# Attention mask added by a TensorE product; four other moves between engines

## What was changed

- `mask_eye`, a bf16 identity, is made once; each score product is followed by a product of it with `mask_add`, into the same bank. GpSimd no longer adds the mask, and VectorE waits for the bias load alone.
- GpSimd adds `bo` to the input in the first group of a batch, not after the attention groups.
- ScalarE splits the weights of the group after the next before item 0 of a group, not after item 2.
- Gelu reads PSUM with `b1` as its bias; VectorE's copy (L1221) is gone.

```diff
@@ gpsimd
-                def add_mask(b, g, q, halves=(0, 1)):
-                    for h in halves:
-                        pool.wait_ge(bias_in[q][h], 16 * (4 * b + g + 1))
-                        half = prob[:, HG * q + 2 * h:HG * q + 2 * h + 2, :]
-                        pool.tensor_tensor(half, half, mask_add[:, q:q + 1, :].to_broadcast([P, 2, S]), ALU.add).then_inc(bias_masked, 1)
-
-                def group(b, g):
-
-                    split_lo(0, ITEMS[0] * b + W0_QK + g + 2)
-                    for q in range(TB):
-                        add_mask(b, g + 1, q)
-
+                pool.wait_ge(keep["ident_in"], 16)
+                pool.tensor_copy(mask_eye[:], ident[:]).then_inc(eye_ready, 1)
...
-                    for g in range(G - 1):
-                        group(b, g)
-                    split_lo(1, ITEMS[1] * b + W1_O)
+                    split_lo(0, ITEMS[0] * b + W0_QK + 2)
                     pool.wait_ge(turn_full, TURNS * b + KB)
                     pool.tensor_tensor(xin[:], xin[:], bcast(row["bo"]), ALU.add).then_inc(xin_biased, 1)
+                    for g in (1, 2):
+                        split_lo(0, ITEMS[0] * b + W0_QK + g + 2)
+                    split_lo(1, ITEMS[1] * b + W1_O)
...
@@ scalar
                 def group(b, g):
                     first, last = g == 0, g == G - 1
+                    if not last:
+
+                        act.wait_ge(proj_full[1], FILLS * b + FILL_QK + g + 2 + START)
+                        split_hi(0, ITEMS[0] * b + W0_QK + g + 2)
                     for i in range(16):
...
-                        if i == 2 and not last:
-
-                            act.wait_ge(proj_full[1], FILLS * b + FILL_QK + g + 2 + START)
-                            split_hi(0, ITEMS[0] * b + W0_QK + g + 2)
...
+                        act.wait_ge(proj_full[s], FILLS * b + FILL_F + 2 * i + c // 2 + 1 + START)
+
+                        act.wait_ge(g_lo, NF * b + f - 1 + START)
+                        act.activation(gel[:, s, :], proj[s][:], ACT.Gelu_apprx_sigmoid, bias=col["b1"][:, f:f + 1]).then_inc(proj_read[s], 1)
                         act.wait_ge(proj_read[s], FILLS * b + FILL_F + 2 * i + c // 2 + 1 + START)
-
-                        act.wait_ge(g_lo, NF * b + f - 1 + START)
-                        act.activation(gel[:, s, :], wide[:, s, :], ACT.Gelu_apprx_sigmoid).then_inc(geled, 1)
-                        act.wait_ge(geled, NF * b + f + 1)
...
@@ tensor
-                    t.matmul(score[i % 2][:], stack[g % 2][:, j, 0, q * P:(q + 1) * P], stack[g % 2][:, j, 1, :], start=True, stop=True) \
-                        .then_inc(score_full, 1)
+                    t.matmul(score[i % 2][:], stack[g % 2][:, j, 0, q * P:(q + 1) * P], stack[g % 2][:, j, 1, :], start=True, stop=False)
+                    t.matmul(score[i % 2][:], mask_eye[:], mask_add[:, q, :], start=False, stop=True).then_inc(score_full, 1)
...
@@ vector
                     if i % 2 == 0:
-                        v.wait_ge(bias_masked, 32 * b + 8 * g + i // 2 + 1 + START)
+                        v.wait_ge(bias_in[i // HG][i % HG // 2], 16 * (4 * b + g + 1))
...
-                    def widen(f):
-                        v.wait_ge(proj_full[f % 2], FILLS * b + FILL_F + f // 2 + 1 + START)
-                        v.tensor_scalar(wide[:, f % 2, :], proj[f % 2][:], col["b1"][:, f:f + 1], None, ALU.add).then_inc(proj_read[f % 2], 1)
-
...
-                        widen(f)
                         gelu_lo(f)
```

More of the change, by code:

```diff
@@ L437, in layers @@
         sel_T = sb("sel_T", [A, A])
+        mask_eye = sb("mask_eye", [P, P], BF16)
         cur = sb("cur", [P, 8])
@@ L478, in layers @@
         qk_hi, qk_lo = sem("qk_hi"), sem("qk_lo")
-        bias_masked, score_full, scored, exped, inv_ready, inverted = (
-            sem(n) for n in ("bias_masked", "score_full", "scored", "exped", "inv_ready", "inverted"))
+        eye_ready, score_full, scored, exped, inv_ready, inverted = (
+            sem(n) for n in ("eye_ready", "score_full", "scored", "exped", "inv_ready", "inverted"))
         probT_full, pv_done, ctx_scaled = (sem(n) for n in ("probT_full", "pv_done", "ctx_scaled"))
@@ L483, in layers @@
         ctx_hi, ctx_lo = sem("ctx_hi"), sem("ctx_lo")
-        z2_ready, res_biased, geled, g_hi, g_lo, ff2_done = (sem(n) for n in ("z2_ready", "res_biased", "geled", "g_hi", "g_lo", "ff2_done"))
+        z2_ready, res_biased, g_hi, g_lo, ff2_done = (sem(n) for n in ("z2_ready", "res_biased", "g_hi", "g_lo", "ff2_done"))
         y_ready, y_biased, hid_wide, hid_ready, mixed, out_ready = (sem(n) for n in ("y_ready", "y_biased", "hid_wide", "hid_ready", "mixed", "out_ready"))
@@ L506, in _ @@
                 for signal in (*w_hi, *w_lo, *proj_full, *proj_read, probT_full, tok_ready, mask_ready, mixed, ff2_done,
-                               pv_done, g_lo, turn_lo, scored, *turned_copied, ctx_scaled, bias_masked, out_ready):
+                               pv_done, g_lo, turn_lo, scored, *turned_copied, ctx_scaled, out_ready):
                     sp.sem_inc(signal, START)
@@ L651, in _ @@
                 split_lo(0, W0_QK + 1)
-                pool.wait_ge(mask_ready, 1 + START)
-                for q in range(TB):
-                    add_mask(0, 0, q)
                 pool.wait_ge(consts_in, 16 * 12)
@@ L676, in _ @@
                     split_lo(*chunk_item(b, 1, 1))
-                    if more:
-                        pool.wait_ge(mask_ready, b + 2 + START)
                     for f in range(6, NF):
                         split_lo(*chunk_item(b, f // 4, f % 4))
-                        if more and f >= 8:
-                            add_mask(b + 1, 0, (f - 8) // 2, (f % 2,))
                         if more and f < 6 + TB:
@@ L986, in group @@
                             pv(b, *((g, i // 4 - 1) if i > 1 else (g - 1, TB - 1)))
+                t.wait_ge(eye_ready, 1)
                 for k in range(KB):
@@ L991, in _ @@
                 for b in range(0, B):
+                    t.wait_ge(mask_ready, b + 1 + START)
                     for i in range(S_LEAD):
@@ L1085, in number_mask @@
                     v.wait_ge(mask_in, 16 * (b + 1))
-                    v.wait_ge(bias_masked, 32 * b + START)
                     v.tensor_scalar(mask_add[:], mask8[:], MASKED, None, ALU.mult).then_inc(mask_ready, 1)
```

## The computation

```python
# field step on x: (16, 512, 512), then per batch b of 16, S = D = 512, 16 heads of 32, FF = 2048
x = _ln(src) * (1.0 + scale) + shift
q, k, v = (x @ W + bias, split in heads)
scores = einsum('bhqd,bhkd->bhqk', q / sqrt(32), k) + attention_bias     # bias (16, 16, 512, 512)
scores = where(src_mask, -inf, scores)                                   # mask (16, 1, 512, 512)
ctx = softmax(scores) @ v
x = x + (ctx @ Wo + bo)
h = _ln(x) * g2 + beta2
x = x + gelu2(h @ W1 + b1) @ W2 + b2          # gelu2(x) = x * sigmoid(1.702 x)
# then a small adapter of 128 channels chosen by domain, layer norm, and a rotation
```

## The kernel as it stood

| what | before |
|---|---|
| time, median of 3 (lowest to highest) | 5038.13 us (5034.03 to 5039.47) |
| profiled execution: time, span | 5074.56 us, 5072.0 us |
| mean granted TensorE clock | 0.921 |
| busy: PE, DVE, ACT, POOL | 4190.8, 3288.4, 2343.1, 2431.2 us |
| chain that ended last: PE, DVE, ACT, POOL | 36%, 20%, 10%, 6% of the span |
| of it the mask addition, L638 | 2% |
| low-part subtraction L1225, mean | 1081 ns, x256 |
| copy of the inverses L1125, one of them | 2.15 us |

### Its profile

One profiled execution on the slowest core, in us unless ns is written; L12 is line 12 of the kernel. 1 busy time (PEld: TensorE's weight loads), 2 busy tenths in 40 slices (PEclk: granted clock), 3 DMA queues, 4 the chain that ended last, 5 costly groups with the idle time before them and its releaser, 6 DMA issues.

```text
span 5072.0 us, 69560 instructions
## 1 busy us (share of the span) xinstructions
PE 4190.8 (83%) x24784; PEld 3047.7 (60%) x24784; DVE 3288.4 (65%) x6295; ACT 2343.1 (46%) x4444; POOL 2431.2 (48%) x1148
## 2 busy tenths in 40 slices
PE   7995788887888888888888888887889788888887
PEld 3431566665666566666666666665666565666665
DVE  8981656566665756576666766666766757665764
ACT  0012544546363645546363645545363635445362
POOL 0000564545556464545556464645455554645453
PEclk9995899999989999998999899999989899999999
DMA  3323744536353645435353635545363636445351
GB/s 118 111 92 79 203 147 122 173 97 184 104 175 127 192 127 146 152 110 171 105 175 119 187 123 143 159 116 170 104 182 109 187 127 169 145 119 163 103 168 50
DMA packets 534757, 704.22 MB, mean 139 GB/s; under 512 B 45280, under 2 KB 254992, under 8 KB 534384
## 3 DMA queue, kind: packets, MB, share of 16 engines
q1 hardware_dynamic: 517520, 666.23, 44.5%
q10 hardware_dynamic: 16896, 33.56, 1.8%
HBM read 529.30 MB, written 35.72 MB: 111 GB/s over the span
## 4 chain that ended last, share of the span: by engine, by line
PE 36%; DVE 20%; ACT 10%; issue 7%; POOL 6%; SPq 5%; DMA 5%; ACTq 0%; DVEq 0%; POOLq 0%
PE bank L862 22%; SPq L536 5%; PE bank L907 5%; PE bank L943 3%; DVE parts L1225 3%; PE bank L966 3%; POOL prob L638 2%; POOL w L627 2%; PE bank L931 2%; DVE prob L1133 2%; DVE xin L1095 2%; DMA prob<-in_fside_Bx16xSxS 2%; ACT prob L713 2%; DVE xin L1081 2%; DVE wide L1221 2%
## 5 line engine op out<-in xcount | busy, mean ns | idle before, releaser
L638 POOL TENSOR_TENSOR prob<-prob,mask_add 128x1024 f32<-128x1024 f32 x512 | 1150.5, 2272 | 430.1 <-DMA prob<-in_fside_Bx16xSxS 429.8
L627 POOL TENSOR_TENSOR w<-w_raw,w 128x1024 fp32r<-128x1024 f32 x240 | 605.4, 2522 | 762.0 <-ACT w L704 633.3
L713 ACT ACTIVATE prob<-prob,low 128x512 f32<-128x512 f32 x1024 | 732.7, 717 | 347.4 <-DVE low L1133 346.2
L943 PE MATMUL bank<-ident,prob 128*128 128x128 f32 x4096 | 677.5, 293 | 199.7 <-ACT probT L731 188.3
L943 PEld LDWEIGHTS bank<-ident,prob 128*128 128x128 f32 x4096 | 520.8, 151 | 372.4 <-ACT prob L713 255.7
L1133 DVE CUSTOM_DVE_ANT_0 prob<-bank,prob 128x512 f32<-128x512 f32 x1024 | 695.2, 680 | 0.5 <-issue 0.5
L627 POOL TENSOR_TENSOR stack<-V,stack 128x1024 fp32r<-128x1024 f32 x144 | 356.4, 2476 | 561.6 <-ACT stack L704 561.4
L931 PE MATMUL bank<-stack 128*128 128x512 f32 x1024 | 493.2, 484 | 102.2 <-DMA stack<-parts 55.2
L731 ACT ACTIVATE probT<-bank 128x512 f32<-128x512 f32 x768 | 449.6, 587 | 258.1 <-PE bank L943 257.6
L907 PE MATMUL bank<-xT,w 128*128 128x512 f32 x1152 | 423.6, 472 | 136.6 <-POOL w L627 136.6
L826 ACT ACTIVATE gel<-wide 128x512 f32<-128x512 f32 x256 | 161.9, 632 | 786.3 <-DVE wide L1221 786.3
(11 more groups left out here) (182 smaller groups left out, 6578.7 us busy)
## 6 DMA issues: line engine op xcount, KB each, us to landing
prob<-in_fside_Bx16xSxS SPq DMA_DIRECT2D x512, 512.0 KB, 5.1
stack<-parts SPq DMA_DIRECT2D x1024, 128.0 KB, 2.4
V<-in_L_cond_W SPq DMA_DIRECT2D x256, 256.0 KB, 3.9
w_raw<-in_L_cond_W SPq DMA_DIRECT2D x256, 256.0 KB, 3.0
field<-in_x SPq DMA_DIRECT2D x16, 1024.0 KB, 5.4
x<-total ACTq DMA_DIRECT2D x16, 1024.0 KB, 6.0
xin<-x SPq DMA_DIRECT2D x16, 1024.0 KB, 5.6
w_raw<-in_L_cond_Wv SPq DMA_DIRECT2D x64, 256.0 KB, 2.8
```

The source lines that it names most:

```text
L627: pool.tensor_tensor(w[s][:, 1, :], w_raw[s], w[s][:, 0, :].bitcast(F32), ALU.subtract).then_inc(w_lo[s], 1)
L638: pool.tensor_tensor(half, half, mask_add[:, q:q + 1, :].to_broadcast([P, 2, S]), ALU.add).then_inc(bias_masked, 1)
L713: act.activation(prob[:, i, :], prob[:, i, :], ACT.Exp, bias=low[:, i:i + 1], scale=-1.0, accum_out=total[:, g % 2, i:i + 1]).then_inc(exp ...
L943: mm = t.transpose(turned[e % 2][:, k * P:(k + 1) * P], prob[:, i, k * P:(k + 1) * P], ident[:])
```

## Forecast, written ahead of the run

TensorE was taken to bound most of the layer part, VectorE the feed-forward's second half. Terms -60 - 40 - 104 + 145 + 88 = +29 us gave 5067 us, range 4965 to 5160 us.

## Timing with the edit

Run time stayed within half a per cent, down by 0.27%.

The changed kernel takes 5024.51 us (median of 20 runs, 4998.01 to 5035.4), the kernel before 5036.44 us (median of 20, 5014.03 to 5054.54). The ratio is 0.9973, with a 95% interval of 0.9962 to 0.9984: faster by a quarter of a per cent. Besides the mask, three parts were moved (the bo addition, the weight split, the gelu), not the four of the title.

What follows compares the result with a forecast made beforehand.

Steps and rivals of the forecast that it cites:

- the terms gave +45: Mask moved to TensorE: products cost 145 us, 100 us come back from GpSimd and VectorE, +45 us.
- 1024 mask products, 60% of 239 us on the path: 145 us: Attention groups on TensorE: products of 0.233 us each, 239 us in all, 60% counted because groups 2 and 3 have slack.
- the strongest way to the other side: Attention: TensorE's idle fifth absorbs most mask products and ScalarE catches up, about 4970 us; chance of faster 0.37.
- GpSimd's additions give back 60 us: GpSimd: 512 mask additions of 2.27 us end; about 100 us of the chain ran through them, 60 comes back.
- VectorE's stretched operations 40 us: VectorE operations beside GpSimd work, the 1081 ns low-part subtraction and the copy of the inverses, shorten: 40 us back.
- Gelu from PSUM, 104 us back in the feed-forward: Feed-forward: the widening leaves VectorE, gelu no longer waits behind an input adaptation; 6.5 us a batch back, 104 us.
- The early split holds ScalarE, and TensorE gets no free bank: 88 us: Attention groups 1 and 2: item 5 comes some 3.5 us later, group 2 adds 2 us; 5.5 us a batch, 88 us.

## Review

### Why the prediction was wrong

The forecast was 29 us slower; the kernel became 12 us faster. The main cause of the measured outcome is one part that eats the others. The early split of the weights on ScalarE costs 185 us: with it alone put back after item 2, the kernel took 4839.1 us, 3.9% less than before. The other parts save some 197 us together (5036.4 to 4839.1), and 12 are left.

The measured steps, against the forecast's terms: adding only the mask product in place of GpSimd's additions took the kernel from 5039.6 us (its median beside those runs) to 4931.1 us, -108 us where the terms gave +45. Gelu from PSUM and the early bo addition on top of it led to 4839.1, -92 us where the terms gave -104 for the gelu and nothing for the addition. The early split then led to 5024.5, +185 us where the term was +88.

Point by point:

- *1024 mask products, 60% of 239 us on the path: 145 us.* This step failed, and it is the one that gave the sum its sign. Leaving the products out of the changed kernel brought 39.5 us. The forecast called groups 0 and 1 dense, though its own row has TensorE idle 5.5 of 31 us in a group 1. With the products TensorE's two longest waits in attention are 140 us shorter (258.2 + 116.5 us without them, 164.8 + 70.2 with them). A part came back through the clock: the mean granted clock was 0.934 with the products and 0.919 without. The forecast named such gaps as the strongest way to the other side and gave it too little weight.
- *GpSimd's additions give back 60 us, since only 2% of the chain ran through them, and VectorE's stretched operations 40 us.* Mis-sized, and read from the wrong row. With the mask on TensorE alone the kernel took 108 us less after paying for the products. Much of the additions' price stood in the chain under VectorE's name: the three operations that prepare the next batch's input between the feed-forward's chunks took 2.4 to 2.8 us (medians) in the trace before, and in that run 0.54 and 0.69 us for two of them.
- *Gelu from PSUM, 104 us back in the feed-forward.* The size of the stage's gain was about right, 7.05 us a batch in its second half, but the cause was shared. The gelu alone brought 59 us, and took 51.23 us for that half; the mask alone took 48.30 us, and both together 48.57, where TensorE had no gap left (48.53 of 48.60 us busy). Either part fills most of the same gap, so their gains don't add up.
- *The bo addition, given no price.* A miss. In the trace before, the addition (4.51 us) lay beside a VectorE subtraction that took 5.01 us in its place, 0.75 us where none is beside it, and TensorE idled 4.53 us. With the split after item 2, the early addition is worth some 76 us: group 3 takes 20.46 us a batch, against 25.20 with the mask moved alone. That is an estimate from the stages of two traces, and most of the 92 us above; so the gelu adds little once the mask additions are gone. In the changed kernel the addition's move brought only 17 us (5041.7 us with the addition behind the weight splits again, 5024.5 early), since the early split had moved the addition onto the low part of Q in group 0 (4.75 us where it otherwise takes 0.67).
- *The early split holds ScalarE, and TensorE gets no free bank: 88 us.* The mechanism was right, the size half. ScalarE stood 100.5 + 89.2 us in front of loads that had not landed. Groups 1 and 2 paid 131 us: with the early split there alone the kernel took 4970.3 us. The forecast counted only the lateness of item 5, 3.5 us in group 1, and 2 us in group 2, where the traces have 3.9 and 4.3. It left out the clock: in the wait of one group 1 the granted clock fell to 0.50 and stayed there for 5.1 us of work, and the mean clock was 0.934, against 0.951 with the split after item 2. Group 0's 54 us weren't foreseen.

The errors had both signs. The parts other than the split were forecast at -59 us and brought -197; the split at +88 us and cost 185. The sum missed by 41 us and had the wrong sign; that it came so near is luck, as two errors of about 100 us or more cancelled.

The page "SBUF — State Buffer" of the Trainium skill, section "Who interferes with whom", states that a VectorE instruction with two SBUF inputs contends with a GpSimd instruction that reads SBUF. The traces agree: 5.01 us beside the 4.51 us addition, while the score operation, one of whose two inputs is in PSUM, kept its 680 ns in the kernels before and after alike. Of VectorE's two-port modes the page states that the engine which issues first has the shared pair of ports for the whole instruction and that the other "fully blocks". Here the subtraction, which starts 0.05 us after the addition, was held as long as that.

What stays open: the execution profiled before was 36 us above its median, so the differences between the two traces are some 2 us a batch too large somewhere, and no second trace of that kernel was taken. Of the 200 us that the products did not cost, the filled waits (140 us) and the clock (at most 72 us) are estimates from two traces; the products' price without the early split was not measured, nor was the early bo addition alone.

### What to carry to other kernels

A wait for a DMA in an in-order engine belongs as late as the data's first use allows: before placing it, compare the time of the issue with the time at which the engine gets there, since all that stands behind the wait moves with it, and here the clock fell in it as well. Where a VectorE operation takes several times its minimum, look at what GpSimd runs beside it: in these traces the cost belonged to that operation, and the chain of waits booked it to VectorE. When several moves are made at once, time each alone: two that fill the same gap don't add up, and one that costs 3.7% can hide behind the rest.

### What the runs showed of the hardware

- A VectorE `tensor_scalar` of 128x512 with a single full tensor as input, from SBUF to SBUF, was held as well: 2368 ns median in the kernel before, 541 ns with GpSimd's mask additions gone. With the additions kept and only the gelu moved, so that fewer of them lay beside it, the median was 540 ns too.
- A short wait of TensorE had a stretch at the lower clock behind it: in a group 1 of the changed kernel TensorE was busy 3.42 of 6.30 us, the clock fell to 0.50 while it idled (4.61 us in all), and the 5.1 us of work behind it were granted 0.50.
- More work on TensorE went with a higher clock: with 1024 more products the mean granted clock was 0.934 against 0.919, and with the early split undone, where TensorE idles less, 0.951.
